# A vision tower layer on one core: TensorE's expert loop written out, its transposes split by row count, and two token operations moved

## The edit

TensorE's loop over steps 7 to 14 is a Python loop, so the steps are written out. The two 128-row transposes of the next expert stand between the 128-feature and the 64-feature products of gate and up, and with them the wait for the gather; the two 20-row transposes stand behind the 64-feature products. `tokens(2)` is split: multiply and add stand ahead of the wait for KF and of `products(0)`, the statistics stay between `products(0)` and `products(1)`. The transposes of experts 0 and 1, ahead of the steps, are put in order of their parts too.

```diff
+            tokens(2, with_stats=False)
             dve.wait_ge(s["kf_done"], 1)
             products(0)
-            tokens(2)
+            own.settle()
+            stats(*GROUPS[2], 2, "mv3_done")
             products(1)
...
+            def xpose_part(k, hf):
+                c, n = PART[hf]
+                for i, f in enumerate((0, D2)):
+                    o = i * CAP + c
+                    mm = t_.transpose(bank[4][:, o:o + n], xg[0:n, k, hf, f:f + P], ident[0:n, 0:n])
+                return mm
+
             def xpose(k, gathered):
                 pe.wait_ge(gath[k], gathered)
-                for i, f in enumerate((0, D2)):
-                    for hf, (c, n) in enumerate(PART):
-                        o = i * CAP + c
-                        mm = t_.transpose(bank[4][:, o:o + n], xg[0:n, k, hf, f:f + P], ident[0:n, 0:n])
-                mm.then_inc(s["xg_T"], 1)
-
-            def gate_up(k):
+                xpose_part(k, 0)
+                xpose_part(k, 1).then_inc(s["xg_T"], 1)
+
+            def gate_up(k, next_gath=None):
                 for f in range(FT):
...
+                if next_gath is not None:
+                    pe.wait_ge(gath[1 - k], next_gath)
+                    xpose_part(1 - k, 0)
                 for f in range(FT):
...
                     if f % 3 == 2:
                         mm.then_inc(s["gu_done"], 1)
+                if next_gath is not None:
+                    xpose_part(1 - k, 1).then_inc(s["xg_T"], 1)
...
-                gate_up(k)
-                if not last:
-                    xpose(1 - k, next_gath)
+                gate_up(k, next_gath)
...
-            with pe.Fori(3, E // 2 - 1) as i:
+            for i in range(3, E // 2 - 1):
                 step(i * 2 + 1, 1, i * 16 + 16, i * 16 + 16, i * 32 + 64)
                 step(i * 2 + 2, 0, i * 16 + 32, i * 16 + 16, i * 32 + 64)
```

More of the change, by code:

```diff
@@ L732, in embedded, with tokens @@
                 stats(a, b, 1, "mv2_done")
-            def tokens(g):
+            def tokens(g, with_stats=True):
                 a, b = GROUPS[g]
@@ L743, in tokens @@
                                     ALU.add))
-                own.settle()
-                stats(a, b, 2, "mv3_done")
+                if with_stats:
+                    own.settle()
+                    stats(a, b, 2, "mv3_done")
             dve.wait_ge(ld_xk[0], 16)
@@ L1267, in _, with step @@
             xpose(1, 32)
-            def step(e, k, gu_ready, wd_ready, next_gath, first=False, last=False, group=None):
+            def step(e, k, gu_ready, wd_ready, next_gath, first=False, group=None):
                 pe.wait_ge(s["xgT_done"], e + 1)
```

## What the kernel has to compute

```python
h = layernorm(patches) @ W + b ; h = layernorm(h) ; h = concat([cls, h]) + pos
h = h + irfft(fft(layernorm(h)) * fft(K))      # K from the state-space parameters, per channel
x = layernorm(h)                               # [1184, 192]
scores = sigmoid(x @ gate_weight.T)            # 16 experts
topk_score, topk_ids = top_k(scores.T, 148)    # each expert picks 148 tokens
xg = x[topk_ids]
out = (silu(xg @ Wg.T) * (xg @ Wu.T)) @ Wd.T * topk_score      # 768 hidden features
h = h + zeros.at[topk_ids].add(out) + shared_expert(x)
```

## Baseline

| | |
|---|---|
| time, median of 3 runs | 285.32 us (283.04 to 287.15) |
| the profiled execution's own time | 285.52 us |
| its span in the profile | 283.6 us |
| busy: TensorE, VectorE, ScalarE, GpSimd | 85%, 51%, 35%, 49% |
| granted TensorE clock, mean | 0.946 |
| DMA, mean rate | 158 GB/s |

### Profiler output for the unedited kernel

The page is one execution under the profiler, slowest core; times in us unless marked ns, Lnnn a source line. Parts: engine busy times, 40 slices in busy tenths (PEclk is TensorE's granted clock), DMA queues, the critical chain, the costliest instruction groups (busy, mean ns, idle before and its releaser), DMA issues.

```text
span 283.6 us, 7343 instructions
## 1 busy us (share of the span) xinstructions
PE 240.3 (85%) x3077; PEld 191.9 (68%) x3077; DVE 143.4 (51%) x359; ACT 98.3 (35%) x239; POOL 138.4 (49%) x148
## 2 busy tenths in 40 slices
PE   0499956497679998998999999999999999998950
PEld 0499946243344444886888988898988888887840
DVE  1799999979844888474444335223122121222210
ACT  1888923633366333001232313322133232233110
POOL 4322332457961345227317775475554764543641
PEclk9999995669999999599999999999999999999995
DMA  7999785000111000023467887776977778872411
GB/s 220 315 320 350 282 290 212 9 0 0 50 50 38 0 0 0 2 60 102 124 212 203 235 261 255 218 179 206 278 261 207 198 209 259 271 228 67 102 18 16
DMA packets 17547, 44.72 MB, mean 158 GB/s; under 512 B 3018, under 2 KB 11332, under 8 KB 15476
## 3 DMA queue, kind: packets, MB, share of 16 engines
q1 hardware_dynamic: 12468, 40.08, 42.3%
q0 software_dynamic: 4352, 3.64, 8.7%
q10 hardware_dynamic: 704, 0.67, 0.9%
HBM read 40.67 MB, written 3.71 MB: 156 GB/s over the span
## 4 chain that ended last, share of the span: by engine, by line
PE 65%; DVE 13%; DMA 6%; POOL 5%; issue 4%; ACT 3%; SPq 1%; POOLq 1%; DVEq 0%; ACTq 0%
PE bank L1242 12%; PE fw L1202 9%; PE fw L1210 9%; PE fw L1204 8%; DMA ring<-in_xtok 6%; PE bank L1191 5%; PE bank L1251 3%; PE fw L1098 2%; PE fw L1096 2%; PE fw L1097 2%; PE bank L1148 2%; PE bank L1108 2%; POOL RB L459 1%; POOL RB L461 1%; DVE st L700 1%
## 5 line engine op out<-in xcount | busy, mean ns | idle before, releaser
L506 POOL DMA_INDIRECT out<-co,idn x32 | 48.5, 1515 | 52.4 <-DVE co L941 36.1
L933 DVE TENSOR_TENSOR conv<-conv,fw 128x444 f32<-128x444 f32 x32 | 19.8, 618 | 59.6 <-ACT conv L645 57.7
L497 POOL DMA_INDIRECT co<-x3d,idm x32 | 37.4, 1169 | 24.4 <-DVE scs L916 10.4
L1202 PE MATMUL fw<-conv,ring 128*128 128x148 f32 x180 | 38.6, 296 | 2.3 <-issue 1.2
L645 ACT ACTIVATE conv<-fw 128x444 f32<-128x444 f32 x32 | 17.3, 540 | 61.0 <-PE fw L1212 57.0
L1204 PE MATMUL fw<-conv,ring 128*128 128x148 f32 x180 | 37.3, 289 | 0.0
L1242 PE MATMUL bank<-ring,conv 128*32 128x192 f32 x768 | 34.8, 328 | 1.5 <-DVE co L941 1.5
L409 POOL TENSOR_TENSOR rs<-ve,half 112x4 f32<-112x4 f32 (+3 forms) x14 | 15.4, 1099 | 31.6 <-DVE ve L721 17.9
L1202 PEld LDWEIGHTS fw<-conv,ring 128*128 128x128 f32 x180 | 28.2, 190 | 3.7 <-issue 1.8
L1242 PEld LDWEIGHTS bank<-ring,conv 128*32 128x32 f32 x768 | 24.0, 110 | 6.8 <-issue 1.8
L1204 PEld LDWEIGHTS fw<-conv,ring 128*128 128x128 f32 x180 | 28.4, 190 | 0.0
(11 more groups left out here) (193 smaller groups left out, 437.4 us busy)
## 6 DMA issues: line engine op xcount, KB each, us to landing
ring<-in_Wexp SPq DMA_DIRECT2D x16, 1152.0 KB, 5.6
ring<-in_Wexp SPq DMA_DIRECT2D x16, 576.0 KB, 4.1
RA<-in_xT SPq DMA_DIRECT2D x2, 1344.0 KB, 15.9
ring<-in_xtok SPq DMA_DIRECT2D x2, 672.0 KB, 8.6
ring<-in_xtok SPq DMA_DIRECT2D x1, 1344.0 KB, 17.7
RA<-in_xT SPq DMA_DIRECT2D x1, 1008.0 KB, 18.9
wsh<-in_Wsh SPq DMA_DIRECT2D x1, 864.0 KB, 15.1
x3d<-u SPq DMA_DIRECT2D x5, 168.0 KB, 2.1
```

What stands on the lines that cost most here:

```text
L497: g_.indirect_dma_start(out=xg[0:n, e % 2, hf, :], out_offset=None, in_=x3d, in_offset=row_list(idm[0:n, e, hf:hf + 1])).then_inc(gath[e % ...
L506: g_.indirect_dma_start(out=out_rows, out_offset=row_list(idn[0:n, e, hf:hf + 1]), in_=ob[0:n, e % 2, hf, :], in_offset=None, compute_op=A ...
L933: v.tensor_tensor(hT[:, k, 3 * hf:3 * hf + 3, :].rearrange("p f c -> p (f c)"), sg[:, hf, :], bank[2 * hf + 1][:, 0:3 * CAP], ALU.mult).th ...
L1202: t_.matmul(G[:, c], w[:, WG + a:WG + a + P], xgT[:, k, 0, :], start=(f % 3 == 0), stop=False, skip_group_check=True)
```

## Measured

New time over old: 0.9935, so faster.

| | before | after |
|---|---|---|
| time, median of 20 runs | 285.33 us (283.04 to 287.35) | 284.32 us (281.18 to 288.39) |
| ratio after / before, 95% interval | | 0.9935 (0.9908 to 0.9962) |
| the profiled execution's own time | 285.52 us | 282.69 us |
| its span | 283.6 us | 280.6 us |
| mean granted clock of TensorE | 0.946 | 0.952 |

The kernel is faster by 0.65%, 1.9 us by the ratio (1.1 to 2.6), where 5.1 us were forecast. The ratio leaves executions in a disturbed state out, six of the twenty of the changed kernel, while medians and ranges hold all runs; by the medians alone the gain is 1.0 us.

The account below looks back on a forecast made before the run. The prediction took TensorE's instruction stream to bound the expert part. Transposes 3.9, loop 1.2 and token rows 0.5 sum to 5.6 us, less 0.5 given back: 285.3 becomes 280.2 us, range 277.5 to 283.5.

Parts of the forecast that it names:

- TensorE's stream bounds the expert part: Expert part: TensorE's instruction stream is the bound, with almost no waits recorded over 142 us, so shortening it shortens the kernel.
- The estimate of 0.5 us given back: Whole kernel: of the 5.6 us summed gain, 0.5 us was expected to be lost again in earlier waits.
- the right rival: Expert steps: gathers not there for earlier transposes, 1 us stall in each of 14, 294 us; given little, slower overall 0.03.
- The transposes: 0.28 us a step: Expert steps on TensorE: three changes of row count fewer save 0.28 us in each of 14 steps, 3.9 us.
- The loop: 1.2 us forecast: TensorE's loop turns: three idle stretches of 0.4 us, 1.2 us in all, go when the steps are written out.
- The token rows: 0.5 us forecast: Spectral products: multiply and add moved into VectorE's idle time delay GpSimd's first spectrum 0.7 us, bring its second 0.5 us earlier.

## Review

### Why the prediction missed: the rows were asked for before they had landed

The forecast was 280.2 us, a gain of 5.1 us; the measured gain is 1.9 us. The main cause is a new wait: TensorE asks for the next expert's gathered rows some 1.8 us earlier within each step, and they aren't there. It costs 5.9 us. With GpSimd's gathers moved ahead of its scatters, and TensorE's program untouched, the stretch of the experts (from the transposes of expert 1 to the last down product; 133.93 us in the kernel before) falls from the changed kernel's 132.95 to 127.09 us, TensorE waits for no gather in it, and the kernel takes 277.6 us, 0.971 of the time before. The same move in the kernel before, where no such wait exists, gives nothing (1.003, interval 0.999 to 1.007), so it isn't a gain that the move brings by itself.

**That TensorE's stream bounds the expert part, and what shortens it shortens the kernel: true before, not after.** This step failed. A step took 8.4 to 8.9 us (9.3 in the three that also make index rows), while the loop of transposes, output, scatter, gather and the transposes two steps later ran beside it almost as tightly. In the kernel before, the second part of a gather was issued at 198.81 and its rows transposed at 206.06, 7.3 us later:

```profile
198.81 0.92 POOL L497 DMA_INDIRECT co<-x3d,idm  x1 [0.31 <-issue]
...
206.06 0.92 PE L1191 MATMUL bank<-cst,co 128*128 128x128 f32 x4
```

In the changed kernel the chain of waits that ended last shows such gathers landing 5.0 to 6.7 us after issue. Those are the late ones: all 32 gathers of that kernel have a median of 5.3 us. By the late landings 0.6 to 2.3 us of slack were there; the 128-row transposes moved 1.8 us ahead (the twelve 64-row products lie behind them now), and each step got shorter besides. The records of TensorE's products name 4.6 us of waits, those of its weight loads 6.2, and the whole costs 5.9.

**The estimate of 0.5 us given back was the term that failed, by a factor of twelve.** The prediction named the right rival, gathers that aren't there when the transposes ask, and set it aside because GpSimd issues them over 4 us ahead. Issue isn't landing, and the kernel before records no wait for a gather, which says that slack is above zero and not how large it is. The prediction used no landing time, and the trace of the kernel before has one for the scatters alone (median 3.6 us). The stall of 1 us in each of 14 steps that the rival assumed was too much; six recorded waits of up to 1.5 us were enough.

**The transposes: 0.28 us a step was too small.** The runs fit the mechanism, fewer changes between products of 128, 64 and 20 rows, and give more for each. With the four transposes kept together behind the 64-row products but in the new order, two changes fewer, a step takes 8.12 us instead of 8.37; with three fewer 7.97: 0.13 us for a change, where 0.1 was forecast. With the gathers early the stretch of the experts is 5.2 us shorter than with the loop alone written out (127.09 against 132.31), 0.37 us for each of the 14 steps. The rows of one undisturbed step of the changed kernel say the same:

```profile
140.57 0.41 PE L1213 MATMUL fw<-conv,ring 128*128 128x148 f32 x2
140.82 0.38 PE L1193 MATMUL bank<-cst,co 128*128 128x128 f32 x2
141.13 0.39 PE L1222 MATMUL fw<-conv,ring 64*128 64x148 f32 x1
```

From the last 128-feature product to the first over 64, and from the last over 64 to the down product, it took 0.34 and 1.06 us before, together 1.40; now it takes 0.56 and 0.45, together 1.01. The two 128-row transposes and the change behind them took 0.31 us, so they are also shorter than the 0.16 each taken from their recorded durations. The Trainium skill (TensorEngine Tiling (Array Packing), Key Properties) says that a change of tiling mode drains TensorE; the trace agrees in that the change costs time, since in the kernel before a product over 64 rows starts 0.34 us after the last over 128 where products over 128 stand 0.25 apart.

**The loop: 1.2 us forecast, 1.6 measured alone, nothing in company.** The idle stretches were the visible part; steps around a turn took 8.8 to 8.9 us, the other step of a turn 8.42 to 8.45, against 8.37 written out. Alone it brought 1.6 us of the experts' stretch (283.8 us, 0.993). But with the transposes split the stretch takes the same 132.96 us with the hardware loop as 132.95 with the loop written out: with the loop 2.8 us of waits for gathers stand beside 1.2 us at the turns, without it the waits are 4.6. Once the gathers pace the steps, the loop's turns are free, as far as these two profiles show.

**The token rows: 0.5 us forecast, 1.5 measured.** Alone they brought the kernel to 283.4 us (0.993). The prediction let them delay GpSimd's first spectrum by 0.7 us, with the durations of the trace before. There the sum with `bp` took 1.43 us beside GpSimd's additions of 1.44 and 1.51; moved away it takes 0.76, and those take 1.00 each, so GpSimd's first spectrum isn't delayed. Part of the gain is lost again, as a small VectorE operation between the pairs now takes 0.89 us beside GpSimd instead of 0.17; the second pair's products start 1.5 us earlier, counted from KF's copy. The Trainium skill (SBUF — State Buffer, SBUF: two separate sides) says that VectorE with two operands from SBUF and GpSimd take turns at one shared pair of ports, each for a whole instruction; these rows agree: the sum and the additions are each longer only where they run beside the other.

Sum by the runs: 1.5 for the token rows, 1.6 for the loop and 5.2 for the transposes less 5.9 for the waits leave 2.4 us, within the interval of 1.1 to 2.6 that the times give. The last three are differences between the same stretches, so they add up to its measured 0.98 us by construction; that the token rows' 1.5 us come on top is what the sum tests. The profiled pair differs by 2.8 us, of which 0.7 lie in the routing stretch that the change doesn't touch (43.13 against 42.40 us), where the granted clock was 0.65 and 0.50 from 112 to 116 and 116 to 120 us in the kernel before, 0.71 and 0.86 in the changed one.

Open: how the landing of 5.0 to 6.7 us divides between the gather's own packets and the transfers beside it. The order of issue has a part in it: with the gathers issued first, their median landing from 177 to 264 us is 4.8 us instead of 6.0, and that of the scatters 5.7 instead of 3.9. No run changed the weights' transfers.

### What to carry to other kernels

Before moving a consumer of a transfer earlier, measure the time from issue to landing under the load of that stretch and subtract it from the time to use: "no wait recorded" gives no slack. When a bottleneck engine has 5% cut from its steps, look for the loop through other engines that closes within a step or two, here output, scatter, gather, transposes, and shorten it too: gathers whose buffer is free can go ahead of scatters that aren't needed so soon. And take durations of two engines that run side by side as what they are in company, not as their price elsewhere.

### What the runs showed of the hardware

- A gather of 20 rows in a separate DMA took 5.0 to 6.7 us from issue to landing in the five places where it stood on the chain of waits (median of all 32 gathers: 5.3 us), while the core's queues, the weights above all, moved a mean of 226 GB/s (150 to 240 us). From 177 to 264 us the scatters had a median of 3.6 us in the kernel before and 3.9 in the changed one, and 5.7 with the gathers issued ahead of them.
- A float32 addition of 112x576 on VectorE took 0.76 us beside a GpSimd operation on 112x4 (which took 1.45 us instead of 1.01), and 1.43 us beside additions of 112x384 on GpSimd, whose own went from 1.00 to 1.44 and 1.51 us.
- Three changes of row count fewer between TensorE's float32 products were worth 0.40 us a step (8.37 to 7.97), two fewer 0.25 (8.37 to 8.12).
- TensorE's granted clock in the routing stretch differed from one execution to the next: 0.50 (the lower level, 1.2 GHz) from 116 to 120 us in one, 1.00 (2.4 GHz) in another, in both after 2.4 us of work in the 4 us before. In the slower one the stretch up to the first transposes took 2.4 us more, as much as the effects that this study looked for.
